# Moving one input load three places down the load queue of a four-layer graph kernel

**Profile.** How to read it: one execution, slowest core, us unless ns; L and a number is a source line. 1 busy time by engine, 2 the same in 40 slices (tenths; PEclk the granted TensorE clock), 3 DMA queues, 4 the chain that set the end, 5 groups by cost and what they waited for, 6 DMA issues and landing times. The chain is left out here.

```text
span 137.9 us, 3871 instructions; the slowest of 8 cores (136.1 to 137.9 us)
## 1 busy us (share of the span) xinstructions
PE 121.1 (88%) x1235; PEld 102.6 (74%) x1235; DVE 99.7 (72%) x481; ACT 108.5 (79%) x402; POOL 67.1 (49%) x72
## 2 busy tenths in 40 slices
PE   6998089998994999999999999989998999569770
PEld 2387088976993799789988997879796977367660
DVE  0163527627869598987999797996979778958782
ACT  3136576957995899899987997599969998999440
POOL 0003009996368937588648473554356534580000
PEclk9999855699999999999999999999999999999996
DMA  3999991000000000000000000000000000200204
GB/s 76 216 338 276 324 370 64 5 0 5 0 0 0 5 0 2 0 7 0 5 0 5 0 5 0 0 7 0 2 0 5 0 5 2 72 7 0 76 5 152
DMA packets 2868, 7.02 MB, mean 51 GB/s; under 512 B 288, under 2 KB 1184, under 8 KB 2592
## 3 DMA queue, kind: packets, MB, share of 16 engines
q1 hardware_dynamic: 2848, 6.77, 15.9%
HBM read 5.72 MB, written 1.05 MB: 49 GB/s over the span
## 5 line engine op out<-in xcount | busy, mean ns | idle before, releaser
L1258 POOL TENSOR_TENSOR att<-att,rsum 128x512 f32<-128x512 f32 (+1 forms) x32 | 33.9, 1070 | 38.0 <-DVE rsum L993 38.0
L678 ACT ACTIVATE att<-att,negmax 128x128 f32<-128x128 f32 x128 | 49.7, 394 | 1.9 <-DVE negmax L984 1.8
L678 ACT ACTIVATION_READ_ACCUMULATOR att<-att,negmax 128x1 f32 x128 | 24.6, 192 | 0.0
L358 PE MATMUL bank<-small,att 128*128 128x128 f32 x128 | 19.6, 286 | 1.9 <-DVE x1T L1036 1.9
L686 ACT COPY attT<-bank 128x512 f32<-128x512 f32 x32 | 17.9, 584 | 3.6 <-PE bank L358 3.2
L358 PEld LDWEIGHTS bank<-small,att 128*128 128x128 f32 x128 | 14.8, 146 | 4.1 <-issue 2.9
L984 DVE CUSTOM_DVE_ANT_0 att<-bank,log_adj 128x128 f32<-128x128 f32 x64 | 14.1, 285 | 3.6 <-PE bank L339 3.6
L984 DVE CUSTOM_DVE_ANT_0 att<-bank,edge_b 128x128 f32<-128x128 f32 x64 | 14.3, 285 | 0.8 <-PE bank L339 0.7
L382 PE MATMUL bank<-attT,V 128*32 128x128 f32 x256 | 11.5, 281 | 0.4 <-issue 0.4
L271 PE MATMUL bank<-xT_hi,w_hi 128*128 128x256 f32 x64 | 11.3, 301 | 0.0
L253 PE MATMUL bank<-w_hi,mxT_hi 128*128 128x258 f32 x32 | 9.8, 308 | 1.3 <-POOL mxT_lo L1275 0.8
(11 more groups left out here) (102 smaller groups left out, 302.4 us busy)
## 6 DMA issues: line engine op xcount, KB each, us to landing
w_raw<-in_weights SPq DMA_DIRECT2D x1, 1280.0 KB, 14.3
w_raw<-in_weights SPq DMA_DIRECT2D x4, 256.0 KB, 5.9
X<-in_x SPq DMA_DIRECT2D x1, 1024.0 KB, 16.0
x0T<-in_x_t SPq DMA_DIRECT2D x1, 768.0 KB, 10.1
out<-x4T SPq DMA_DIRECT2D x3, 256.0 KB, 2.7
fc_raw<-in_fc_rev SPq DMA_DIRECT2D x1, 512.0 KB, 11.4
ADJ<-in_adj SPq DMA_DIRECT2D x1, 384.0 KB, 7.3
x0T<-in_x_t SPq DMA_DIRECT2D x1, 256.0 KB, 4.8
```

Source lines behind the costliest of these rows:

```text
L358: mm = nc.tensor.transpose(bank[:, AT0 + hf, s * N:(s + 1) * N], att[:, j, hf * HALF + s, :], ident)
L678: ins = nc.scalar.activation(att[:, j, s, :], att[:, j, s, :], ACT.Exp, bias=negmax[:, j, s:s + 1], scale=-1.0, accum_out=asum[:, j, s:s + 1])
L1258: nc.gpsimd.tensor_tensor(att[:, j, part, :], att[:, j, part, :], rsum[:, j, part].unsqueeze(2).broadcast_to([P, part.stop - part.start, N ...
```

**Old kernel.**

- time, median of 3 runs: 139.75 us (139.49 to 140.44)
- the profiled execution's own time: 139.65 us
- its span on the slowest core (core 5): 137.9 us; the 8 cores 136.1 to 137.9
- TensorE busy: 121.1 us (88%)
- ScalarE busy: 108.5 us (79%)
- VectorE busy: 99.7 us (72%)
- GpSimd busy: 67.1 us (49%)
- read from HBM, written: 5.72 MB, 1.05 MB

**Reference program.**

```python
def layer0(x, adj):                       # 8 heads of 32, b = 64 graphs, n = 128, d = 256
    q, k, v = heads(x @ Wq.T + bq), heads(x @ Wk.T + bk), heads(x @ Wv.T + bv)
    logits = einsum('bhqd,bhkd->bhqk', q, k) / sqrt(32) + log(clip(adj, 1e-8))[:, None]
    out = merge(einsum('bhqk,bhkd->bhqd', softmax(logits), v)) @ Wo.T + bo
    return layer_norm(x + out, gamma, beta)

def layer1(f, adj):                       # one head; layer3 is the same with other weights
    p = f @ fc_w.T + fc_b
    q, k = p @ q_w.T + q_b, p @ k_w.T + k_b
    m = q + swapaxes(k, 2, 1) + (1.0 - adj) * -1e9
    return softmax(where(m >= 0, m, 0.01 * m)) @ p + f

def layer2(x, adj):                       # 8 heads, with a learnt bias of each edge
    bias = (x @ w_g[:256])[:, :, None] + (x @ w_g[256:])[:, None, :] + b_g + log(adj + 1e-9)
    return attention_8_heads(x, bias) + x

out = layer3(layer2(layer1(layer0(x, adj), adj), adj), adj)
```

**Modification.** One transfer of 768 KB, the x of items two to four, is issued three places later in the queue. Nothing else differs: the same bytes, the same waits, the same order on every other engine.

```diff
             sp.dma_start(ADJ[:, 2:, :], adj[:, 2:]).then_inc(load_adj, 16)
-            sp.dma_start(x0T[:, 1:, :, :], x_t[:, 1:]).then_inc(load_xt, 16)
             sp.dma_start(w_raw[:, EARLY_W - 1], weights[:, EARLY_W - 1]).then_inc(load_w[EARLY_W - 1], 16)
             sp.dma_start(fc_raw[:, :, :, :], fc_rev).then_inc(load_fc, 16)
             sp.dma_start(row_all[:, :], row_consts[0].partition_broadcast(P)).then_inc(load_rows, 16)
+            sp.dma_start(x0T[:, 1:, :, :], x_t[:, 1:]).then_inc(load_xt, 16)
             sp.dma_start(w_raw[:, EARLY_W:], weights[:, EARLY_W:]).then_inc(load_rest, 16)
```

**Outcome.** The kernel now needs 0.93% more time.

| | before | changed |
|---|---|---|
| time, median of 20 runs each | 140.44 us | 141.78 us |
| ratio of the times | | 1.0093, interval 1.0069 to 1.0117 |
| profiled execution: time, longest span | 139.65, 137.9 us | 141.67, 139.8 us |
| spans of cores 0 to 7 in it, us | 136.4, 137.0, 136.3, 137.5, 137.0, 137.9, 136.1, 137.0 | 135.8, 139.8, 139.2, 135.7, 139.4, 135.9, 139.3, 135.0 |

A forecast was written before the change was run, and what follows sets the result against it. The transfer queue was taken to bound the kernel's start; of 3.2 us freed, 0.65 to 1.1 us stayed, summed to about 0.7 us: 139.75 - 0.7 = 139.05 us, range 137.8 to 140.6 us.

The forecast's parts named there:

- the forecast gain: Whole kernel: an earlier start was to save about 0.7 us, from 139.75 to 139.05 us.
- What bounds the start: Start: the transfer queue bounds; TensorE stands 3.48 us for fc_raw, which should land near 14.0 instead of 17.15 us.
- Where the x lands: Start: x0T lands at about 17.4 us, so ScalarE's cast moves from 16.21 to 17.4 us, 1.2 us later.
- What the late cast costs: Start: all eight exponentials run 18.0 to 21.1 us, behind the cast; first scaling starts at about 19.9 us.
- What is left as gain: Start: of 3.2 us only 0.65 to 1.1 us stays, from the next exponentials and the first scaling starting earlier.
- The half clock: TensorE at 24 to 26 us runs at 0.50 clock, so 1.1 us of earlier start is worth 0.55 us.
- The rival: Second item's products: half clock costs two microseconds more, x0T a microsecond later, giving 141.3 us; slower by over 1%: 0.12.

**Why the prediction was wrong.**

The prediction was 139.05 us with a range of 137.8 to 140.6 us, and 0.63 for a change within 1%. Measured were 141.78 us against 140.44 us of before, 0.9% slower: within that 1%, but to the other side and outside the range. Of the 2.73 us between forecast and result 0.69 us is the starting point (139.75 us was the median of three executions, 140.44 us that of twenty), 0.70 us the forecast gain that did not come, and 1.34 us the loss.

**Main cause.** The moved load now stands behind the load of the row constants, and that load takes 2.2 to 2.9 us on one core of each pair (0 and 1, 2 and 3, 4 and 5, 6 and 7) and 0.3 us on the other. The x of the second item landed at 18.7 to 19.2 us on four cores and at 15.3 to 15.5 us on the other four. The delay runs through to the end: against core 0, core 1 cast this x 3.79 us later, made the first copy of transposed attention 3.82 us later and ended 4.0 us later. In the profiled executions the four fast cores ended 0.6 to 2.0 us earlier than before and the four slow ones 2.4 to 3.2 us later, and the slowest core is the metric. Measured side by side, with a second effect (the leaky step below) kept out of both kernels, the mean span over the cores was 136.89 us in both, while the slowest core rose from 138.16 to 138.79 us and the gap between the two cores of a pair from 0.88 to 2.60 us. With the row constants put behind the x the kernel took 0.9986 of before and the gap was 1.1 us; with the same bytes read from 128 rows instead of one it took 0.9991 and the gap was 0.6 us.

Point by point:

- *What bounds the start.* It was said that TensorE, and VectorE behind it, wait for the gates' matrices until 17.15 us, and that without the moved load these land near 14.0 us. Right, and they came even earlier: they landed at 12.3 to 13.3 us on all cores, and TensorE's wait of 3.5 us was gone.
- *Where the x lands.* This is the step that failed. It was put at "about 17.4 us", where the gates' matrices and row constants had landed before, on every core alike. The mean over the cores was near that, 17.2 us, but no core had it. The place came from core 5, the slowest of before, whose row constants followed its matrices by 0.3 us. On cores 0, 2 and 4 of the same trace they followed by 2.3 to 2.5 us. That was easily missed: only loads that nobody needed early stood behind them, so it showed in the landing times, in a rate of 100 GB/s at 14 to 16 us on core 0 and in one wait of 0.69 us, of VectorE on core 0. The term for the slow cores was 1.3 to 1.8 us too small. Of the 3.3 to 3.8 us between the two cores of a pair the row constants' load makes up 1.9 to 2.6 us; the rest is the x itself, which took 0.7 to 1.5 us longer on the slow core, and in two pairs the matrices, which landed 0.8 us later there.
- *What the late cast costs.* It was said that the exponentials follow the cast one behind another, and that the first scaling starts some 2.5 us behind it. Right: 19.28 to 21.75 us on core 1, 15.49 to 17.96 us on core 0.
- *What is left as gain.* The 0.65 to 1.1 us were read on core 5, which was late in the kernel before. In the changed kernel the first copy of transposed attention follows the cast by 6.7 us on every core, so a cast at 17.4 us gives 24.1 us: earlier than the 24.85 us of core 5 before, but later than the 23.92 us of the mean over the cores. The gain failed to show where the x did land near the forecast. With the row constants read from 128 rows (cast at 16.3 to 17.1 us) the first scaling started at 19.23 us in the mean over the cores, against 20.06 us before, but the kernel took 0.9991 (0.9951 to 1.0031) of before, which excludes 0.7 us only just. And with the row constants read from 128 rows in the old order too, that order took 0.9963 of before (0.9923 to 1.0004), and its first copy started at 23.41 us against 23.46 us: there the move by itself gained nothing that was seen.
- *The half clock.* It was named as the way to the other side, with 2 us, beside an x one microsecond later. On core 1 the clock was granted at 0.50, the lower of its two levels (1.2 GHz), from about 18 to 28 us, against 16 to 26 us on core 5 of before; TensorE had been busy for 1.1 us of the last two before it fell on core 1, and not at all at 14 to 16 us on core 5. So it came later and lasted no longer. From the first copy of transposed attention to the third, the delay against core 5 of before grew only from 1.16 us (26.01 against 24.85) to 1.29 us (32.93 against 31.64). The rival's time of 141.3 us was near the measured one, which was luck: its main part was not the cause.
- *A second loss that nobody named.* The leaky step of VectorE took 1.31 us instead of 0.43 us in the profiled execution, on all cores, because GpSimd started 10 to 20 ns ahead of it. From the first copy of transposed attention to the end the cores took 113.61 us in the mean, against 112.98 us before. Two more traces with the long step, of the kernel with the row constants behind the x and of the old order with them from 128 rows, had 113.59 and 113.75 us; two with the short one, of the new order with the row constants from 128 rows and of the changed kernel as it is on another chip, had 112.90 and 112.69 us. A wait that keeps GpSimd behind the step made it 0.43 us again and gave 112.93 us in the changed kernel. So the long step costs some 0.7 us where it happens, by these traces. The size is not firm: the old order with the same wait had 113.3 us in two traces, and in one more trace of the changed kernel with the long step three cores had only 112.9 to 113.0 us.

**How the 0.9% divides.** With that wait in both kernels the ratio was 1.0040 against 0.9999, side by side. On another chip the changed kernel with the wait took 1.0032 of before, and, without that wait, 0.9986 with the slow read behind the x and 0.9991 with no slow read. That is 0.4 to 0.5% for the split of each pair into a fast and a slow core, every time with overlapping intervals. The slowest core, on the one chip 0.6 us above that of before (both with the wait) and on the other 0.8 us, and the gap of 2.6 us in a pair on both point the same way. Set against the 1.0093 of the first measurement, taking the split away is worth 1%, but that compares two measurements that did not run side by side (the row constants from 128 rows gave the kernel before 0.9963 too). So the split is the part of the loss that is shown; what the collision, the leaky step behind GpSimd's start, adds in an average execution lies between nothing and 0.6% and stays open. The same changed kernel had the long step in two profiled executions and the short one in a third, the order before had the short one as it was and the long one with its row constants read from 128 rows, and executions that are not profiled do not show it.

Not settled either is why only one core of a pair reads the row slowly. Which one it is changes between executions. In one trace, of the changed kernel with the wait, both cores of a pair shared it (1.8 and 1.3 us). That one row read 128 times is needed for it is shown by the run that reads 128 rows instead: the bytes and the place in the queue were the same.

The Trainium skill bears on two of these. "HBM Reference", Specifications (TRN2), says that the two cores of a pair share one memory's bandwidth, and that a change bound by transfers is to be timed with the pair active. The trace agrees in part: in the changed kernel core 1 moved 66 GB/s at 12 to 14 us beside 247 GB/s on core 0, so over two microseconds the pair is far from an even division. "SBUF — State Buffer", SBUF: two separate sides, says that VectorE and GpSimd share a port pair as an exclusive lock, which a VectorE operation with two inputs in SBUF needs when the GpSimd operation reads SBUF, and that whoever starts first keeps it for the whole instruction. The trace agrees: the leaky step has two such inputs, GpSimd's scaling reads SBUF, and the step took 0.43 us when first and 1.31 us when 10 ns behind.

**What to carry to other kernels.**

A load's landing time is set by everything issued ahead of it, the small ones too: before moving a load, look at the gap between landings on every core, not on the slowest alone, since a slow transfer with nothing urgent behind it hardly shows in the waits (0.69 us on one core of eight here). A gain read on the slowest core is not yet one of the kernel: ask where the change would put the other cores. When the metric is the slowest core, a change can leave the mean where it is and still lose; compare the spread, between kernels that ran side by side. A constant that is read many times from one short row is best kept away from the loads on which the start hangs, or stored in full, which took the gap in a pair from 2.8 to 0.6 us here. When two profiled executions differ by a collision of a few nanoseconds, profile the same kernel again before it is put down to the change.

**What the hardware showed that was not expected.**

- Copying one row of 1,044 bytes from HBM to 128 partitions (130.5 KB) took 0.1 to 0.5 us on one core of a pair and 1.6 to 3.2 us on the other, in 19 of the 20 pairs of five profiled executions in the changed order (two of them with the wait); in the last pair it took 1.3 and 1.8 us. In the first trace of the order before three pairs showed it, and the fourth took 0.3 us on both cores. From 128 rows of HBM it took 0.3 to 1.3 us on every core.
- A VectorE instruction that started 10 to 40 ns behind a GpSimd one of 1.04 us took 1.29 to 1.31 us instead of 0.43 us, in four profiled executions. All eight cores fell the same way in each execution, and one and the same kernel fell both ways.
